# A rebuilt head in a fused rotation and transformer block: angles folded on chip, pivots by one absolute sum, two batches side by side

### What does this kernel compute?

```python
B, T, H, D = 2, 1024, 288, 64        # 16 heads of 18, MLP 1152

def rotate(x, cond, P, W, b):
    v = silu(cond) @ W.T + b                     # 2016 angles for each of 2 batches
    A[iu, ju], A[ju, iu] = v, -v                 # skew matrix, 64 x 64
    R = expm(A)
    U, _ = qr(P)                                 # P is 288 x 64
    z = x @ U
    return x + (z @ R - z) @ U.T

def block(x, c):
    sh1, sc1, g1, sh2, sc2, g2 = split(silu(c) @ w_mod + b_mod, 6)
    qkv = (ln(x) * (1 + sc1) + sh1) @ w_qkv + b_qkv
    q, k = ln(q) * g_q, ln(k) * g_k              # per head
    o = softmax(q @ k.T * 18 ** -0.5) @ v
    x = x + g1 * (o @ w_proj + b_proj)
    h = gelu((ln(x) * (1 + sc2) + sh2) @ w1 + b1)
    return x + g2 * (h @ w2 + b2)

out = block(rotate(x, cond, P, W, b), cond)
```

### What does the change do?

- Each iteration: the row of Z that the next matmul streams is copied by ScalarE, no longer by VectorE, from the second half of the partitions, where Z now stands a second time; the pivot is one `tensor_reduce` of absolute values over two columns of M (its own and the diagonal's root, put there by a matmul with an identity), no longer a `scalar_tensor_tensor` behind the sign. VectorE does the step of M before the step of Z, and TensorE the matmuls of M and N before that of Z. LAG is 9.
- The rows of R are made by GpSimd, from a copy of Z, no longer by VectorE.
- Angles: first of the other matmuls (iterations 9 to 20, 128 columns a piece, 12 pieces), then folded by 8 DMAs from SBUF to SBUF issued by ScalarE. The weights for them are loaded ahead of x transposed, and w_mod ahead of x.
- z0, angles and modulation are cut to pieces of 128 or 144 columns; the two batches of the exponential and the two halves of the tokens of z0 take different partition halves by `tile_position`. The pieces stand in a table (EXTRAS): one in an iteration up to 32, two from 33 on; no piece where the diagonal of Z is read.
- GpSimd's constants are ordered anew, and made in part from one identity.

```diff
-LAG = 8
+BLK = 8
+LAG = 9
+def head_extras():
+    at = [[] for _ in range(D + LAG)]
+    for n in range(4 * NC):
+        at[LAG + n].append(("angles", n))
+    at[26].append(("lower", 0))
+    at[28].append(("skew", 0))
+    at[30].append(("term", 0))
+    for n in range(TAYLOR):
+        at[32 + 2 * n].append(("product", n))
+        if n + 1 < TAYLOR - 1:
+            at[33 + 2 * n].append(("term", n + 1))
+    for n in range(TAYLOR, ROUNDS):
+        at[44 + 3 * (n - TAYLOR)].append(("product", n))
+    rest = [("z0", n) for n in range(NT // 2 * NC)] + [("mod", n) for n in range(4 * NC)]
+    late = [("modT", n) for n in range(4)] + [("gate", n) for n in range(8)]
+    cost = {"product": 2}
+    for it in range(21, D + LAG - 1):
+        if it % BLK == BLK - 1:
+            continue
+        room = 1 if it < 33 else 2
+        while rest and sum(cost.get(kind, 1) for kind, _ in at[it]) < room:
+            at[it].append(rest.pop(0))
+    for n, piece in enumerate(late):
+        at[D + LAG - 1 - len(late) // 2 + n // 2 - 1].append(piece)
...
         @block.sync
             sp.dma_start(cond_sb[:, :, :], cond_t.rearrange("(c p) b -> p c b", p=KC)).then_inc(cond_loaded, 16)
+            sp.dma_start(Wf, W_fold.rearrange("(c p) n -> p c n", p=KC)).then_inc(wf_loaded, 16)
+            sp.dma_start(bf[:, :], b_fold).then_inc(wf_loaded, 16)
             for b in range(B):
                 sp.dma_start(xT_head[b], x_t[b].rearrange("(c p) t -> p c t", p=KC)).then_inc(xt_loaded[b], 16)
-            sp.dma_start(Wf, W_fold.rearrange("(c p) n -> p c n", p=KC)).then_inc(wf_loaded, 16)
-            sp.dma_start(bf[:, :], b_fold).then_inc(wf_loaded, 16)
...
-            sp.wait_ge(vsb_ready, 1)
-            for b in range(B):
-                sp.dma_start(v_dram[b], v_sb[b:b + 97:32, :]).then_inc(v_stored, 16)
-            sp.wait_ge(v_stored, 16 * B)
-            sp.dma_start(fold, v_dram.rearrange("b g (r j) -> (g r) b j", j=D)).then_inc(fold_loaded, 16)
...
         @block.gpsimd
+            def rows_of_r():
+                buf = (n_rs - 1) % 2
+                pool.wait_ge(diag_ready, 2 * n_rs)
                 pool.tensor_tensor(diag_rs[:, :], diag[:, :], neg_half[0:D, 0:1], ALU.pow).then_inc(diagrs_ready, 1)
+                pool.wait_ge(diagrs_ready, n_rs)
+                pool.tensor_tensor(diag_r[:, buf:buf + 1], diag[:, :], diag_rs[:, :], ALU.mult).then_inc(r_ready, 1)
+                pool.tensor_scalar(R_half[:, buf, :], z_rows[:, :], diag_rs[:, 0:1], 0.5, ALU.mult, ALU.mult).then_inc(r_ready, 1)
...
         @block.scalar
+            def keep_row(k):
+                act.wait_ge(z_ready, k + 1)
+                act.activation(z_row[:, k + 1:k + 1 + D], ps[D:P128, 0, k + 1:k + 1 + D], ACT.Copy, scale=0.5).then_inc(zrow_ready, 1)
+            def keep_v():
+                act.wait_ge(v_ready, 1)
+                act.activation(v_sb, ps[:, 3, :], ACT.Copy).then_inc(vsb_ready, 1)
+                act.wait_ge(vsb_ready, 1)
+                for b in range(B):
+                    for g in range(4):
+                        act.dma_start(fold[8 * g:8 * g + 8, b, :], v_sb[32 * g + b:32 * g + b + 1, :]).then_inc(fold_loaded, 16)
...
+            for it in range(D + LAG):
+                if it < D - 1:
+                    keep_row(it)
+                for kind, n in EXTRAS[it - 1] if it > 0 else ():
+                    if kind in keep:
+                        keep[kind](n)
...
         @block.tensor
+            def pivot_column(j):
+                pe.wait_ge(r_ready, 2 * j + 1)
+                return pe.matmul(M[0:D, D + j:D + j + 1], eye, diag_r[:, j % 2:j % 2 + 1], start=False, stop=False, skip_group_check=True)
...
+            def head_z0(n):
+                q, c = n // NC, n % NC
...
+                for j in range(2):
+                    at = P128 * (2 * q % TILES + j)
+                    mm = pe.matmul(ps[halves(j), 5 + q % 2, 0:P128], P_sb[:, c, :], xs[:, at:at + P128],
+                                   start=(c == 0), stop=(c == NC - 1), tile_position=(0, D * j))
...
+            def expm_product(n):
...
+                if j < 1:
+                    expm_term(n, True)
+                for m in range(2):
+                    for b in range(B):
+                        rows = halves(b)
+                        old = eye2[rows, :] if n == 0 else X[rows, (n - 1) % 2, m, :]
+                        left = skew[rows, m ^ 1, :] if j >= 1 else X[rows, (n - 1) % 2, m ^ 1, :]
+                        mm = pe.matmul(ps[rows, to, D * m:D * m + D], left, old, start=(j == 1), stop=True,
+                                       tile_position=(D * b, D * b), skip_group_check=True)
+                mm.then_inc(xp_ready, 1)
...
             for it in range(D + LAG):
+                if it == LAG - 1:
+                    pivot_column(0).then_inc(rcol_ready, 1)
+                if LAG <= it < D - 1 + LAG:
+                    update_mn(it - LAG)
                 if it < D - 1:
                     update_z(it)
-                if LAG <= it < D - 1 + LAG:
-                    update_mn(it - LAG)
+                for kind, n in EXTRAS[it]:
+                    extra[kind](n)
...
         @block.vector
             def z_step(k):
...
                 dve.reciprocal(z_rcp[:, :], Z[0:D, k:k + 1]).then_inc(zrcp_ready, 1)
-                dve.tensor_copy(z_row[:, k + 1:k + 1 + D], Z[0:D, k + 1:k + 1 + D]).then_inc(zrow_ready, 1)
                 dve.wait_ge(zrcp_ready, k + 1)
-                dve.scalar_tensor_tensor(out=z_col[:, :], in0=Z[0:D, 0:D], scalar=z_rcp[:, 0:1], in1=elim_mask[:, k, :],
+                dve.scalar_tensor_tensor(out=z_col[:, :, :], in0=twice(Z[0:D, 0:D]), scalar=z_rcp[:, 0:1], in1=twice(elim_mask[:, k, :]),
                                          op0=ALU.mult, op1=ALU.mult).then_inc(zcol_ready, 1)
             def m_step(k):
...
+                if k < D - 1:
+                    dve.tensor_reduce(pivot[:, :], M[0:D, k:r_at + 1:r_at - k], AX.X, ALU.add, apply_absolute_value=True).then_inc(pivot_ready, 1)
                 dve.tensor_scalar(signs[:, k:k + 1], M[0:D, k:k + 1], 0.0, -0.5, ALU.is_ge, ALU.add).then_inc(sign_step, 1)
...
+                dve.wait_ge(pivot_ready, k + 1)
+                dve.reciprocal(pivot_rcp[:, :], pivot[:, :]).then_inc(prcp_ready, 1)
                 dve.wait_ge(sign_step, k + 1)
-                dve.scalar_tensor_tensor(out=pivot_half[:, :], in0=M[0:D, k:k + 1], scalar=signs[:, k:k + 1],
-                                         in1=R_half[:, k:k + 1], op0=ALU.mult, op1=ALU.add).then_inc(pivot_ready, 1)
-                dve.scalar_tensor_tensor(out=w_row[:, k % 2, :], in0=M[0:D, 0:D], scalar=signs[:, k:k + 1], in1=R_half[:, :],
+                dve.scalar_tensor_tensor(out=w_row[:, k % 2, :], in0=M[0:D, 0:D], scalar=signs[:, k:k + 1], in1=R_half[:, at, :],
                                          op0=ALU.mult, op1=ALU.add).then_inc(w_ready, 1)
-                dve.wait_ge(pivot_ready, k + 1)
-                dve.reciprocal(pivot_rcp[:, :], pivot_half[:, :]).then_inc(prcp_ready, 1)
...
             for it in range(D + LAG):
+                if it >= LAG:
+                    m_step(it - LAG)
                 if it < D:
                     z_step(it)
-                if it == D:
-                    scale_r(D // LAG - 1)
-                if it >= LAG:
-                    m_step(it - LAG)
```

More of the change, by code:

```diff
@@ L435, in select, with on_diagonal @@
                                           channel_multiplier=mult)
[L437 to L443, removed]
+            def on_diagonal(ap, value, base, pattern):
+                for j in range(2):
+                    last = select(ap, ALU.not_equal, value, base - D * j, pattern, 1)
+                    if j == 0:
+                        step(last)
+                return last
@@ L471, in _ @@
             for j in range(5):
[L472 to L478, removed]
-            pool.memset(lowT, 0.0).then_inc(const_ready, 1)
[L481 to L494, removed]
+                step(pool.tensor_scalar(scaled_i[:, j, :], eye2[:, :], float(j + 2), None, ALU.mult))
+            pool.memset(lowT, 0.0).then_inc(const_ready, 1)
+            masks(3)
+            rows_of_r()
+            masks(4)
+            rows_of_r()
+            pool.wait_ge(fold_loaded, 16 * 4 * B)
+            pool.wait_ge(wf_loaded, 32)
             pool.tensor_tensor(fold_b, fold, bf[:, :].unsqueeze(1).broadcast_to([32, B, D]), ALU.add).then_inc(foldb_ready, 1)
@@ L498, in _, with centre_weights @@
                 pool.tensor_tensor(part, fold_b, mask[:, :].unsqueeze(1).broadcast_to([32, B, D]), ALU.mult).then_inc(vparts_ready, 1)
+            masks(5)
+            step(pool.memset(ident[:, :], 0.0))
+            select(ident[:, :], ALU.not_equal, 1.0, 0, [[-1, P128]], 1).then_inc(ident_ready, 1)
+            def centre_weights(c):
+                rows = P128 if c < 2 else REM_ROWS
+                wq = w_qkv_sb[0:rows, c, 0:2 * H].rearrange("p (h d) -> p h d", d=HD)
```

(195 more changed lines are left out.)

285 lines of the change are left out of this document (123 added, 162 removed).

### What does the profiler show before the change?

One profiled execution on the slowest core, in us unless ns is written; L12 is line 12 of the kernel. 1 busy time (PEld: TensorE's weight loads), 2 busy tenths in 40 slices (PEclk: granted clock), 3 DMA queues, 4 the chain that ended last, 5 costly groups with the idle time before them and its releaser, 6 DMA issues.

```text
span 664.4 us, 12841 instructions
## 1 busy us (share of the span) xinstructions
PE 589.1 (89%) x4396; PEld 305.8 (46%) x4396; DVE 344.3 (52%) x1128; ACT 372.1 (56%) x622; POOL 184.0 (28%) x320
## 2 busy tenths in 40 slices
PE   5999099995899889999999999999976999999997
PEld 3555068972466542222222222232124677766676
DVE  3777046763488671132131313130825887777885
ACT  0000010102576679999999999999954334444342
POOL 8520093604476630000000000000014343344330
PEclk9999999999999899999999999999996999999999
DMA  8981200000000000000300000020000000000000
GB/s 181 249 207 16 62 1 1 1 1 0 1 0 1 1 1 1 1 2 1 99 0 0 0 0 0 0 80 1 0 2 1 19 10 18 10 19 19 18 9 28
DMA packets 13967, 17.66 MB, mean 27 GB/s; under 512 B 5882, under 2 KB 12058, under 8 KB 13636
## 3 DMA queue, kind: packets, MB, share of 16 engines
q1 hardware_dynamic: 13924, 17.11, 10.0%
HBM read 14.73 MB, written 2.38 MB: 26 GB/s over the span
## 4 chain that ended last, share of the span: by engine, by line
PE 41%; ACT 19%; issue 13%; DVE 11%; SPq 11%; POOL 2%; ACTq 1%; DMA 1%; DVEq 0%; POOLq 0%
ACT arena L769 13%; PE ps L1088 8%; PE ps L1075 5%; PE ps L1201 4%; PE ps L1010 3%; SPq L389 3%; SPq L383 3%; ACT arena L811 2%; SPq L392 2%; DVE arena L1588 2%; PE ps L916 1%; PE ps L994 1%; PE ps L1021 1%; PE ps L855 1%; PE ps L1096 1%
## 5 line engine op out<-in xcount | busy, mean ns | idle before, releaser
L769 ACT ACTIVATE arena<-ps 128x1024 f32<-128x1024 f32 x256 | 238.5, 1066 | 6.5 <-PE ps L1075 4.8
L1088 PE MATMUL ps<-arena,v_op 128*32 128x512 f32 x1024 | 137.3, 609 | 0.5 <-ACT arena L769 0.5
L1075 PE MATMUL ps<-arena 64*128 64x512 f16 x512 | 89.4, 386 | 15.2 <-ACT arena L769 9.4
L1075 PEld LDWEIGHTS ps<-arena 64*128 64x128 f16 x512 | 21.5, 93 | 128.3 <-ACT arena L769 91.5
L1201 PE MATMUL ps<-arena 128*128 128x256 f16 x432 | 58.4, 276 | 5.1 <-DVE arena L1584 5.1
L823 ACT ACTIVATE arena<-ps,b_sb 128x256 f32<-128x256 f32 x72 | 33.2, 471 | 50.8 <-PE ps L1202 50.8
L1455 DVE COPY o_acc<-ps 128x512 f32<-128x512 f32 x16 | 11.1, 691 | 97.3 <-PE ps L1088 97.3
L1212 PE MATMUL ps<-arena 128*128 128x288 f16 x288 | 56.7, 286 | 0.0
L588 POOL COPY v_op<-v_all 128x576 f32 (+1 forms) x8 | 5.4, 671 | 181.2 <-PE ps L1088 181.2
L1201 PEld LDWEIGHTS ps<-arena 128*128 128x128 f16 x432 | 40.7, 98 | 16.2 <-issue 6.0
L1010 PE MATMUL ps<-arena 128*128 128x288 f16 x192 | 44.2, 296 | 0.0
(11 more groups left out here) (224 smaller groups left out, 1049.9 us busy)
## 6 DMA issues: line engine op xcount, KB each, us to landing
arena<-in_W_fold SPq DMA_DIRECT2D x1, 2304.0 KB, 22.8
x_sb<-in_x SPq DMA_DIRECT2D x2, 1152.0 KB, 29.7
out<-arena SPq DMA_DIRECT2D x16, 144.0 KB, 1.8
arena<-in_w_mod SPq DMA_DIRECT2D x1, 1944.0 KB, 20.1
qkn<-in_w SPq DMA_DIRECT2D x1, 1296.0 KB, 6.4
qkn<-in_x_t SPq DMA_DIRECT2D x1, 1152.0 KB, 8.1
v_all<-in_x_t SPq DMA_DIRECT2D x1, 1152.0 KB, 12.8
qkn<-in_w SPq DMA_DIRECT2D x1, 1152.0 KB, 5.5
```

Of the source, the lines that this page charges most:

```text
L769: act.activation(prob[:, u % 8, :], ps[:, 2 * slot_of(u):2 * slot_of(u) + 2, :].rearrange("p a q -> p (a q)"), ACT.Exp, scale=HD ** -0.5). ...
L1075: mm = pe.matmul(bank(slot, e), qk_op[rows, 1 - par, 1, h, P128 * kt:P128 * kt + P128], qk_op[rows, 1 - par, 0, h, 512 * a:512 * a + 512], ...
L1088: mm = pe.matmul(ps[32 * h:32 * h + 32, 6 + a, :], v_op[:, par, kt, h, :], prob[:, (2 * w + h // 2) % 8, 512 * (h % 2):512 * (h % 2) + 512 ...
```

### How fast was the old version?

| | before |
|---|---|
| median of 3 runs | 664.55 us (662.04 to 664.78) |
| span of the profiled execution | 664.4 us; no separate time is given for it |
| busy, share of the span | TensorE (PE) 89%, ScalarE (ACT) 56%, VectorE (DVE) 52%, GpSimd (POOL) 28% |
| PE busy in 50 to 75, 75 to 100, 100 to 125, 125 to 150, 150 to 170 us | 18.0, 17.0, 23.5, 24.7, 11.3 us |
| DVE busy in the same stretches | 13.1, 8.0, 18.4, 17.3, 6.3 us |
| DMA share of 0 to 25, 25 to 50, 50 to 75, 75 to 100 us | 0.90, 0.90, 0.14, 0.08 |
| granted TensorE clock, 0 to 200 us | 1.00 |

### What was predicted before the run?

The head's serial elimination was taken as the bound, with some 514 us behind its last sign left almost unchanged. Terms 11 + 15 - 2.5 + 3 gave about 27 us less, 637 us; predicted 636, range 620 to 650.

### What happened to the run time?

Slower: a run takes 3.2% more time than it did.

The changed kernel takes 687.0 us (median of 4 runs, 684.41 to 687.87) against 664.55: 1.032 times as long, 95% interval 1.028 to 1.036. This ratio and those of the experiments compare undisturbed executions of the two kernels timed together, so they need not equal the quotient of two medians. The profiled execution took 684.41 us with a span of 682.6, 18.2 us more than before.

A forecast was written before the change was run, and what follows sets the result against it.

The forecast's parts named there:

- The forecast's own terms: In the head: 11 us from the stall, 15 from iterations, minus 2.5 for lag and diagonal copies, plus 3 from gates.
- Step that failed first: Head, TensorE's wait for angles: folding earlier within SBUF removes VectorE's 16.04 us idle time; net gain about 11 us.
- Step that failed second: Elimination's 64 iterations: half pieces cut 1.81 us to 1.47, or 1.7 from iteration 33 on; 15 us less.
- The slower way that was named: Some 40 iterations: two pieces cost a whole 1.08 us more each, 43 us against 27 gained; 680 us, slower given 0.04.
- Gates that end earlier: In the head's sum: gates ending earlier give about 3 us back.

The follow-up runs named there:

- both edits: Changed kernel with loads held back until the fold has landed, and Z on 64 partitions with its row copied by VectorE; 650.8 us, 0.977 of the kernel before.

### Why was the prediction wrong?

The forecast was 636 us, from a fold that no longer stalls the chain (11 us gained net) and shorter iterations (15 us). Measured were 687.0 us against 664.55. (The forecast's own terms add up to 26.5 us, which makes 638.) The head's last sign came 18.35 us later instead of earlier: 14.2 us by the stalls (29.2 against 15.0), 3.4 by a later first sign, and 0.8 by the 63 steps between first and last sign.

**Main cause: the fold on chip ran into the loads of the two gain rows.** These are 4096 pieces of 72 bytes. For 12 us of their way the DMA engines moved 8 GB/s; ScalarE needed 22.73 us to issue the fold's eight DMAs, and they landed near 78.5 us. TensorE stood still for 21.3 and 7.9 us, where the old way through DRAM had cost 15.0. With the gain rows loaded once per partition (light gain rows, below), and nothing else changed, the same DMAs at the same time took 5.86 us to issue, TensorE waited 4.4 us, and the kernel took 660.9 us, 26 less.

- *Step that failed first: the stall comes of angles that "travel through DRAM on a queue still busy with loads", so folding earlier and within SBUF ends it, and eight issues cost ScalarE about 4.5 us.* The queue was busy, but with what was not asked. The old stall had the same source: with light gain rows the kernel before lost its 15.0 us wait and took 652.0 us, still going through DRAM. The change moved the fold from behind these loads to beside them. Two issues at 1.13 us were the price once the loads were nearly through; the eight took 5.86 us without the gain rows, near the 4.5 forecast, and 22.73 us with them.
- The change also put the copy of Z's row on ScalarE, behind those issues, and so stopped the chain at 43 us already. What that place costs by itself is not measured: the kernel with the copy on VectorE also had Z on 64 partitions, as before the change (649.1 us), and its shorter iterations brought the fold's issue ahead of the gain rows. By the trace it cost little here, since four iterations later the chain stands again until 80.05 us, for the folded angles themselves.
- *Step that failed second: half a piece brings an iteration to the chain's 1.47 us, two half pieces or a product to 1.7, and the mean from 1.83 to 1.6.* The chain on VectorE did get shorter. From the pivot's sum to the end of m_col it takes 0.72 us (21.16 to 21.88), where sign to m_col had taken 1.02. But TensorE was left out of the sum. Z on both partition halves means a stationary operand of 128 columns, and it took back what the shorter piece gave: 1.81 us an iteration beside the angles, before and after. From first to last sign, less the stalls, the 63 steps took 1.92 us each, against 1.91 before: 1.78 in the first 24 and 2.01 in the other 39. With light gain rows, putting Z back on 64 partitions took the iteration to 1.41 us, the mean to 1.62 and the kernel from 660.9 to 639.25 us. There the first 24 steps take 1.45 us and the other 39 take 1.72, close to the 1.47 and 1.7 of the forecast, which was right for a kernel without the doubled Z; only the mean it started from, 1.83, was too low.
- *The slower way that was named, 680 us if the partition halves don't run side by side, did not happen, though the time came out near it.* A product of both batches, eight instructions, takes 0.69 us; half as many took 0.63 before. A piece of z0 for two times 128 tokens takes 0.69 us, where 256 tokens took 1.11.
- *Gates that end earlier, about 3 us back: none came.* VectorE no longer waits 1.36 us for the last gate behind the last sign, but the small product of signs and identity that follows took 1.81 us instead of 0.21, and the next stage starts 2.6 us after the last sign in both kernels.
- The first sign came 3.4 us later (17.95 against 14.57): most of Z's steps ahead of it took 1.38 us instead of 1.10, and the first began 1.3 us later.

Taken away one after the other, the two causes leave the last sign at 168.36 us with both, at 143.78 without the gain rows' effect, and at 123.15 without the doubled Z as well. They don't simply add: with Z on 64 partitions the gain rows cost 9.8 us (649.1 against 639.25) and not 26: the fold got ahead of them, and a pause of 9.4 us in TensorE's matmuls, told below, is what they leave.

So without the gain rows' effect on either side, the rebuilt head is still slower, 660.9 against 652.0 us, with the doubled Z; without that it gains 12.8 us.

The Trainium skill's page "DMA: Bandwidth & Descriptors", section "Issuing engines are not separate DMA queues", says that DMAs of different engines run on the same 16 DMA engines and interleave. The trace agrees: in the changed kernel the fold's pieces, issued by ScalarE, move between those of SyncE's gain rows, from 45.9 to 77.4 us. The section also calls the time to issue usually small relative to the DMA itself; here eight issues took 22.73 us beside the gain rows and 5.86 without, and the measurement decides. The Trainium skill's page "TensorE: Matmul & The Clock Gate", section "LDWEIGHTS (loading the stationary operand)", lets a load's time grow with the columns of the stationary operand; the trace agrees in direction: for Z, 209 ns a load at 64 columns before, 307 at 128 after.

### What carries over to other kernels?

When a chain waits for a small transfer, look at what else is in flight, by number of pieces and not by bytes alone: 288 KB in 72-byte pieces held the eight issues for 22.73 us, and with the 2.3 MB of x still loading beside them they took 5.86. An engine in a serial chain that also issues DMAs holds up the chain while it issues them (22.73 us here, 5.86 at best). And when a copy is taken off one engine by widening another engine's operand, put the second engine's new time into the iteration's sum before counting the first engine's gain.

### What did the runs show of the hardware that was not expected?

- In the changed kernel the DMA engines were hardly busy at 8 GB/s, which points at a limit ahead of the moving. Where, the records don't show; it was not tried. Nor was it separated whether the number of pieces, their 72 bytes, or the fact that all 2048 of a row read the same 72 bytes makes them slow. The 4096 pieces moved from 45.6 to 77.9 us; the 256 of the light load, as small and with 128 reads of each row, from 45.6 to 46.7, so the number has a large part.
- TensorE pauses inside a group of matmuls that wait for nothing: 9.9 us in the kernel whose loads start only when the fold has landed, 9.4 with Z on 64 partitions, 6.1 with both edits. All three had the gain rows in flight, and with Z on 64 partitions the pause is absent with light gain rows (649.1 against 639.25 us, otherwise the same kernel). It comes at the same place of the program in all three, after the fifth matmul of the same product, though at 81.8, 68.9 and 65.8 us; and in each a DMA of the kind "instruction", 16 KB, starts 2.2 to 2.4 us before it ends (at 89.2, 75.9 and 69.7 us). That the engine waited for its own program behind these loads fits all of this, but no run shows which engine's program it was. It need not come every time: two executions of the first of these kernels took 660.8 and 662.5 us where the others took 669 to 674, and one of the second 640.6 where the others took 649 to 650.
- VectorE's small product of signs and identity after the last sign took 1.81 us (0.21 before), just as long as a GpSimd instruction that began 0.07 us earlier. Why was not tested.
